# Two value tiles projected before the first keys, and ScalarE issuing two heads of the last key stacks

## The edit

- SP's queue loads x tiles 0 and 1, then Wv in three pieces of 128 rows, and only then x tiles 2 and 3 and Wk.
- Tiles 0 and 1 get their inverse deviation one by one. TensorE turns them and at once projects their values into two banks of `ps_s`; ScalarE copies them out, GpSimd adds the bias. The later value projections begin at tile 2.
- Wv is split piece by piece: high parts on ScalarE, low parts of pieces 0 and 1 on VectorE, of piece 2 on GpSimd. The split of Wv in one go, later, is gone.
- The warm-up matmuls go from 12 + 7 to 6 + 2 + 3.
- Of the last four heads' keys (block column 2) ScalarE issues the stacks of two heads, after its ninth staged block; SP issues the other two, and then the stacked queries as before.

```diff
-STD_TILES = ((0, 2), (2, TPH), (TPH, NT))
-WARM_UP = 12
-WARM_AFTER = (0, 7)
+STD_TILES = ((0, 1), (1, 2), (2, TPH), (TPH, NT))
+WARM_UP = 6
+WARM_AFTER = (2, 3)
...
@@ sync
-            for i in range(4):
-                load_x(i)
+            load_x(0)
+            load_x(1)
+            for c in range(KC):
+                sp.dma_start(w_raw[2][:, c], Wv[P * c:P * (c + 1), :]).then_inc(wv_ld[c], DMA)
+            load_x(2)
+            load_x(3)
             load_w(0, Wk, wk_ld[0], 0)
             load_w(1, Wq, wq_ld[0], 0)
...
-            sp.dma_start(w_raw[2][:], Wv.rearrange("(c p) n -> p c n", p=P)).then_inc(wv_ld, DMA)
...
             for c in range(KC):
                 sp.wait_ge(kq_lo, BLOCK_ORDER.index((K1, c)) + 1)
-                for j in range(GH):
-                    stack_k(c, j)
+                for j in range(GH if c < KC - 1 else GH // 2):
+                    stack_k(sp, c, j)
...
@@ gpsimd
+            def split_wv(c):
+                pool.wait_ge(wv_hi, c + 1)
+                nc.gpsimd.tensor_tensor(wv[:, 1, c].bitcast(f32r), w_raw[2][:, c], wv[:, 0, c], ALU.subtract).then_inc(wv_lo[c], 1)
+
             invert_std(0)
             invert_std(1)
-
+            split_wv(KC - 1)
             invert_std(2)
+            invert_std(3)
...
             load_adj(DVE_MASKS)
+            pool.wait_ge(bv_ld, DMA)
+            for t in range(FIRST_TILES):
+                pool.wait_ge(v_first_copied, t + 1)
+                nc.gpsimd.tensor_tensor(v[:, t, :], v[:, t, :], b_v[:], ALU.add).then_inc(v_biased, 1)
...
@@ scalar
+            def split_wv(c):
+                act.wait_ge(wv_ld[c], DMA)
+                nc.scalar.copy(wv[:, 0, c].bitcast(f32r), w_raw[2][:, c]).then_inc(wv_hi, 1)
+
+            def copy_first_v(t):
+                act.wait_ge(v_first, t + 1)
+                nc.scalar.copy(v[:, t, :], ps_s[:, 1 + t, 0:D]).then_inc(v_first_copied, 1)
+
             split_h(0)
+            split_wv(0)
             split_h(1)
+            split_wv(1)
+            split_wv(2)
             split_wk(0)
+            copy_first_v(0)
+            copy_first_v(1)
             split_h(2)
             split_h(3)
...
-            act.wait_ge(wv_ld, DMA)
-            nc.scalar.copy(wv[:, 0].bitcast(f32r), w_raw[2][:]).then_inc(wv_hi, 1)
             for m in range(3, EARLY_BLOCKS):
                 stage_high(m)
+            act.wait_ge(kq_lo, BLOCK_ORDER.index((K1, KC - 1)) + 1)
+            for j in range(GH // 2, GH):
+                stack_k(act, KC - 1, j)
...
@@ vector
-            for i in range(2):
-                for t in range(*STD_TILES[i]):
-                    statistics(t)
-                moments(i)
-                if i == 0:
-                    normalise(0)
-                    normalise(1)
+            statistics(0)
+            moments(0)
+            statistics(1)
+            moments(1)
+            normalise(0)
+            normalise(1)
             split_h(0)
             split_h(1)
+            for c in range(KC - 1):
+                dve.wait_ge(wv_hi, c + 1)
+                nc.vector.tensor_tensor(wv[:, 1, c].bitcast(f32r), w_raw[2][:, c], wv[:, 0, c], ALU.subtract).then_inc(wv_lo[c], 1)
+            statistics(2)
+            statistics(3)
+            moments(2)
             normalise(2)
             normalise(3)
...
-            dve.wait_ge(wv_hi, 1)
-            nc.vector.tensor_tensor(wv[:, 1].bitcast(f32r), w_raw[2][:], wv[:, 0], ALU.subtract).then_inc(wv_lo, 1)
...
-            for t in range(NT - LATE_V):
+            for t in range(FIRST_TILES, NT - LATE_V):
                 move_v(t)
...
@@ tensor
+            def project_first_v(t, n, c):
+                a, b = TERMS[n]
+                pe.wait_ge(h_lo if a else h_hi, t + 1)
+                pe.wait_ge(wv_lo[c] if b else wv_hi, 1 if b else c + 1)
+                last = nc.tensor.matmul(ps_s[:, 1 + t, 0:D], h_tile(a, t)[:, c].bitcast(f32r), wv[:, b, c].bitcast(f32r),
+                                        start=(n == c == 0), stop=(n == len(TERMS) - 1 and c == KC - 1))
+                if n == len(TERMS) - 1 and c == KC - 1:
+                    last.then_inc(v_first, 1)
...
             for t in range(FIRST_TILES):
                 turn_h(t)
                 warm(WARM_AFTER[t])
+            for c in range(KC):
+                for t in range(FIRST_TILES):
+                    project_first_v(t, 0, c)
+                    project_first_v(t, 1, c)
+                for t in range(FIRST_TILES):
+                    project_first_v(t, 2, c)
             for n in LOW_LAST[:-1]:
                 project_first(n, slice(0, FIRST_TILES))
...
-            for t in range(NT - LATE_V - 1):
+            for t in range(FIRST_TILES, NT - LATE_V - 1):
                 project_v(t)
             scores(0)
```

## The program it belongs to

```python
h = relu(layernorm(x))                       # no gain, no bias
q, k, v = heads(h @ Wq + bq), heads(h @ Wk + bk), heads(h @ Wv + bv)
scores = einsum('hqd,hkd->hqk', q, k) / sqrt(32) + beta * adj
scores = where(adj > 0, scores, -9e15)
out = x + merge(einsum('hqk,hkd->hqd', softmax(scores), v))
```

## The kernel as it stood

| what | before |
|---|---|
| time, median of 3 | 233.69 us |
| the profiled execution: time, and span of its slowest core | 233.97 us, 232.2 us |
| PE (matmul) busy | 225.9 us, 97% |
| DVE (VectorE) busy | 195.2 us, 84% |
| ACT (ScalarE) busy | 186.9 us, 81% |
| POOL (GpSimd) busy | 100.1 us, 43% |
| chain that ended last | PE 94%, DMA 3%, SP's queue 1% |
| granted TensorE clock | 0.997 to 1.0 of full speed on all cores |

### Its profile

One profiled execution on the slowest core, in us unless ns is written; L12 is line 12 of the kernel. 1 busy time (PEld: TensorE's weight loads), 2 busy tenths in 40 slices (PEclk: granted clock), 3 DMA queues, 4 the chain that ended last, 5 costly groups with the idle time before them and its releaser, 6 DMA issues.

```text
span 232.2 us, 5577 instructions; the slowest of 8 cores (231.0 to 232.2 us)
## 1 busy us (share of the span) xinstructions
PE 225.9 (97%) x2048; PEld 182.0 (78%) x2048; DVE 195.2 (84%) x352; ACT 186.9 (81%) x342; POOL 100.1 (43%) x91
## 2 busy tenths in 40 slices
PE   7799999999999999999999999999999999999994
PEld 7687899988877787778877787777877788777883
DVE  2779983659889998999989989899898998989952
ACT  2267320469999999999999999999999999999970
POOL 2123699971279208759700294992000001505060
PEclk9999999999999999999999999999999999999999
DMA  6994499989430200020337954002230000133011
GB/s 131 270 329 151 100 249 241 220 224 220 90 50 0 93 0 3 7 89 1 97 59 162 204 99 112 3 3 42 46 52 3 0 4 2 25 46 70 5 25 45
DMA packets 32567, 20.73 MB, mean 89 GB/s; under 512 B 24662, under 2 KB 28252, under 8 KB 32540
## 3 DMA queue, kind: packets, MB, share of 16 engines
q1 hardware_dynamic: 30572, 15.13, 29.0%
q0 software_dynamic: 1968, 5.25, 8.2%
HBM read 9.31 MB, written 1.57 MB: 47 GB/s over the span
## 4 chain that ended last, share of the span: by engine, by line
PE 94%; DMA 3%; SPq 1%; DVE 0%; issue 0%; ACT 0%; DVEq 0%
PE ps_t L955 38%; PE ps_s L929 19%; PE ps_o L979 18%; PE ps_s L883 7%; DMA w_raw<-in_L_gnn_Wk 3%; PE ps_o L883 3%; PE ps_t L912 3%; PE ps_o L912 3%; PE ps_s L991 2%; PE ps_s L895 1%; SPq L331 1%; PE ps_t L850 1%; DVE x_res L807 0%; PE ps_o L850 0%; ACT wk L515 0%
## 5 line engine op out<-in xcount | busy, mean ns | idle before, releaser
L747 DVE CUSTOM_DVE_ANT_0 prob<-ps_s,mask 128x1024 f32<-128x1024 f32 x96 | 115.3, 1213 | 5.7 <-PE ps_s L929 5.7
L575 ACT ACTIVATE prob<-prob,nmax 128x1024 f32<-128x1024 f32 x96 | 111.1, 1166 | 10.9 <-DVE nmax L747 10.9
L955 PEld LDWEIGHTS ps_t<-ident,prob 128*128 128x128 f32 x768 | 86.6, 141 | 15.8 <-ACT prob L575 8.2
L955 PE MATMUL ps_t<-ident,prob 128*128 128x128 f32 x768 | 97.0, 274 | 0.0
L587 ACT COPY pT<-ps_t 128x512 f32<-128x512 f32 x120 | 65.4, 591 | 7.8 <-PE ps_t L955 7.8
L929 PE MATMUL ps_s<-ks,qs 96*128 96x512 f32 x192 | 62.4, 425 | 0.0
L761 DVE COPY pT<-ps_t 128x512 f32<-128x512 f32 x72 | 49.7, 690 | 13.2 <-PE ps_t L955 10.7
L979 PE MATMUL ps_o<-pT,v 128*32 128x256 f32 x704 | 42.5, 382 | 0.1
L488 POOL TENSOR_SCALAR mask<-adj_t 128x1024 f32<-128x1024 f32 x6 | 21.8, 3640 | 34.7 <-DVE nmax L747 28.1
L979 PEld LDWEIGHTS ps_o<-pT,v 128*32 128x32 f32 x704 | 20.8, 109 | 19.2 <-issue 4.4
L929 PEld LDWEIGHTS ps_s<-ks,qs 96*128 96x128 f32 x192 | 30.8, 190 | 2.3
(11 more groups left out here) (75 smaller groups left out, 161.6 us busy)
## 6 DMA issues: line engine op xcount, KB each, us to landing
ks<-k_stage SPq DMA_DIRECT2D x36, 128.0 KB, 4.5
adj_t<-in_adj POOLq DMA_DIRECT2D x6, 512.0 KB, 3.8
qs<-xb SPq DMA_DIRECT2D x12, 192.0 KB, 3.7
qs<-xb POOLq DMA_DIRECT2D x24, 64.0 KB, 4.0
x_res<-in_x SPq DMA_DIRECT2D x36, 32.0 KB, 2.2
out<-x_res SPq DMA_DIRECT2D x36, 32.0 KB, 1.7
mask<-in_adj SPq DMA_DIRECT2D x2, 512.0 KB, 8.7
xb<-in_x SPq DMA_DIRECT2D x4, 192.0 KB, 3.6
```

Source lines behind the costliest of these rows:

```text
L575: nc.scalar.activation(p[:], p[:], ACT.Exp, bias=nmax[pair % 2][:, s, h:h + 1], scale=-1.0, accum_out=rsum[pair % 2][:, h % GH, h // GH, s ...
L747: nc.vector.tensor_tensor_reduce(out=prob[u % P_SLOTS][:], in0=ps_s[:, b:b + 2, :], in1=mask[t % (2 * PAIR)][:].rearrange("p (a n) -> p a ...
L955: last = nc.tensor.transpose(ps_t[T_BANK[u, half]][:, 0, P * k:P * (k + 1)], prob[u % P_SLOTS][:, cols], ident[:])
```

## Expected

The prediction took TensorE, working almost without a gap from 9.99 us, to bound the kernel. 3.1 us of moved value tiles less a 2.1 us later start saved 1.0 us, giving 232.7 us, range 231.4 to 233.9.

## On the chip

New time over old: 1.019, so slower.

The changed kernel takes 238.88 us (median of 4 runs, 236.17 to 239.12) against 233.85 us for the kernel before (233.69 to 234.13). The ratio is 1.019 with a 95% interval of 1.0161 to 1.0218, so the change makes the kernel 5.0 us slower. Predicted were 232.7 us, 1 us faster. The loss is uneven over the cores: in the profiled execution the mean of the eight spans grew by 2.4 us (231.6 to 234.0), the largest by 5.1 us. And it differs from run to run: in the run of 236.17 us no core's mean clock was under 0.998, in the other three (238.86 to 239.12 us) the slowest core's was 0.986 to 0.990.

A forecast was written before the change was run, and what follows sets the result against it.

The forecast's parts named there:

- That TensorE bounds the kernel from 9.99 us on: From 9.99 us TensorE works almost without a gap to the end, so work moved before then comes off the end.
- Two value tiles leave the late stretch: Two of eight value projections, 1.58 and 1.56 us of the chain, leave TensorE's dense stretch: together 3.1 us.
- The whole stretch starts 2.1 us later: TensorE's dense stretch shifts by 2.1 us; the first keys are done near 16.1 us instead of 13.98.
- the later arrival of Wk: In the fill, Wv's 576 KB ahead at 259 GB/s delays Wk about 2.2 us, to near 11.6 us.
- their normalising, expected to end near 12.5 us: VectorE splits two parts of Wv before tiles 2 and 3, whose normalising may end near 12.5 us, not 9.8.
- Six issues handed to ScalarE bring the last queries 4.6 us earlier: In SP's key stacking from 29.22 us (31 issues, 0.77 us each), handing six to idle ScalarE brings last queries 4.6 us earlier.
- The faster stream shouldn't meet a new wait: At the last stacked queries, coming about 4.6 us earlier, no new wait; later loads, moved 2 us, fit the shift.
- The way to the slow side that was named: In the fill, Wk and tiles 2 and 3 over 4 us late, gaps: 234.8 us; slower by over 0.2%: chance 0.17.

## Afterwards

### Why the prediction was wrong

Expected were 232.7 us, 1.0 us less; measured were 238.88 us, 5.0 us more (ratio 1.019, 1.0161 to 1.0218). The main cause is a new wait on the stacking DMAs. Keys and the last queries are copied into the stacked form by one long run of DMA issues on SP. In the kernel before its end had about 2 us to spare (an estimate): the last issue ended at 60.8 us, the data may have come 1.5 us later, as in the changed kernel, and ScalarE's move of the last late query block, which writes into the buffer that these stacks read, ran at 64.3 us. After the change the last issue ended at 66.3 us. On the slowest core ScalarE waited 2.2 us for the data, TensorE stood still for 2.5 us, and the 32 matmuls behind took 3.62 us instead of 1.93. That such lateness is enough was shown by making it alone: the kernel before with nothing changed but a later start of its key stacks took 239.17 us.

1. **That TensorE bounds the kernel from 9.99 us on, so that work moved ahead of it is saved: right for the kernel before, and wrongly carried over.** A second stream with little slack, SP's issues, ran beside it. The chain before showed SP's queue at 1%; after the change it is 10%.

2. **Two value tiles leave the late stretch, worth 3.1 us: right.** The first scores came at 39.88 us instead of 39.66, with a start that was 3.4 us later, so some 3.1 us had gone from between.

3. **The whole stretch starts 2.1 us later: mis-sized, and for the wrong reason.** It was 3.4 us on core 0 (17.34 instead of 13.98 us) and 3.5 us in the mean of the cores (16.87 instead of 13.32). The sum gave 2.2 us to the later arrival of Wk. Wk came only 1.1 us later (10.55 instead of 9.43 us) and then waited, as two other ways were longer. On TensorE of core 0, the warm-up multiplications and the value matmuls, which began at 9.5 us, lasted until 13.45. On VectorE, the splitting of Wv ahead of the statistics of tiles 2 and 3 came first: their normalising, expected to end near 12.5 us, ended at 14.45 (9.77 before). The chain of waits runs over the first way on two cores and over the second on six. There was no free place of 3 us ahead of Wk to fill, only 1.1 us of idle time and the warm-up. Moving work there exchanged it, at a loss: the first scores came 0.2 us later on core 0 and 0.3 us in the mean of the cores (39.39 instead of 39.05). With the warm-up of before put back (and all key stacks on SP) the stretch began 0.5 us earlier in the mean and the median fell by 1.1 us, with intervals that touch.

4. **Six issues handed to ScalarE bring the last queries 4.6 us earlier: this is the step that failed most.** They came 5.5 us later: 3.3 us since the stacks start later with the dense stretch, and the rest since SP's issues became longer, 1.00 us each instead of 0.77, while ScalarE's six took 9.3 us. The row behind the 4.6 us was cut by its window, too: it shows 31 issues from 29.22 us, where the whole run is 36 issues from 25.37 us, at the same 0.77 us each. In the kernel before, this hand-over alone left the time at 233.90 us and SP busy for 27.3 us with 30 issues instead of 27.8 us with 36 (slowest cores; 27.4 instead of 28.1 us in the mean). The Trainium skill, page "Trainium Kernel Development and Optimization", section "Key Constraints", says that DMAs issued from several engines run on the same 16 DMA engines and interleave, and that issuing from several engines at once only saves the sequencer's issue time. The traces agree that a second issuing engine adds no second stream of its own, but show even less saved than the issue time: of the 4.6 us that the six issues were worth on SP, 0.5 us came back in the kernel before.

5. **"The faster stream shouldn't meet a new wait": wrong, and the experiments show that this is the main part of the loss.** The moved tiles let the units (scores, softmax and products of a head and a row tile) run at nearly the old absolute times (first scores 0.2 us later), while the start of the stacks moved by 3.3 us. That the lateness is the cause was shown by making it alone: the kernel before, with only the start of its key stacks held back until the seventh projected block was staged, so that its last queries were issued 5.3 us later on its slowest core, took 239.17 us (ratio 1.022, 1.0176 to 1.0264), with a slow product of 3.64 us on that core. Taking away its worst part points the same way: the changed kernel with the last queries on GpSimd took 235.87 us in the median (235.51 to 238.39), without a hole near 65 us in the profiled run; the same move in the kernel before changed nothing (233.91 us). Who issues the keys is second: with all key stacks back on SP the changed kernel took 239.92 us, with the same wait.

6. **The way to the slow side that was named** (Wk and x over 4 us late, gaps in the fill, 234.8 us) was not what happened: Wk was 1.1 us late, tiles 2 and 3 were late for VectorE's order of work, and the loss arose 50 us further on.

On core 0 the loss adds up by the times of the same TensorE steps in both kernels. The last late projection of queries starts 0.2 us later (57.59 instead of 57.36). The scores behind it start 1.1 us later (65.47 instead of 64.38): here ScalarE and VectorE had waited 1.1 and 1.2 us for stacked keys, so 0.9 us are most likely that wait, which no run took away alone. The first product with the values starts 3.5 us later (68.70 instead of 65.22), 2.4 us of it new, behind the wait for the last queries. It takes 1.7 us longer (3.62 instead of 1.93). Together these are 5.2 us, and the spans differ by 5.1. Only cores 0 and 6 of this execution had the slow product (3.62 and 3.13 us); on the others, without it, the spans were 231.2 to 234.1 us. So most cores lost nothing to 2.9 us, and the slow product made 1.7 us of the loss on the slowest. Of the 2.0 us that stay with the last queries on GpSimd, 0.9 us (4.0 - 3.1) and 1.0 us are seen on its slowest core as the later start and a wait for the first keys; this split was read from one trace and not tested by a run of its own.

### What to carry to other kernels

When work is moved ahead of a dense stretch, all that is triggered inside the stretch moves back by the full shift, while its consumers don't: look for the DMA stream with the least slack, and subtract the shift from it, before counting a gain. Idle time ahead of a stretch is only usable from the moment at which the moved work's operands exist, and only if no other engine's work for the stretch is put behind it. Here the first operands of tile 0 were there at 8.0 us and those of tile 1 at 9.1, of the 10 us ahead of the stretch, and the splitting of Wv pushed the normalising of the next tiles back. And a long run of DMA issues is a resource of its own, even where the page puts its queue at 1% of the chain; a second issuing engine may give back little of it.

### What the runs showed of the hardware

DMA issues got longer where several engines issued and the DMA engines were full. In the kernel after, SP's key stacks took 0.58 us each at the shortest and 2.27 at the longest, and ScalarE's 1.5 us in the median:

```profile
L330 SPq DMA_DIRECT2D ks<-k_stage x30: 582/654/2267, 28.7 to 58.1; - x30
L330 ACTq DMA_DIRECT2D ks<-k_stage x6: 578/1500/2464, 35.4 to 42.6; - x6
```

The columns are shortest, median and longest in ns, then first and last start in us. SP's first ones, from 28.7 to 30.6 us, took 0.6 us each, with GpSimd issuing too and the DMA engines at a share of 0.50. Most of the long ones fall between 32 and 45 us, where GpSimd (to 40.5 us) or ScalarE (35.4 to 44.7 us) issued too and the share was 0.96 to 1.01. Two long ones stand outside it, of 1.54 us at 46.7 and 2.10 us at 51.4. Whether the other engines' issues or the full DMA engines lengthen them was not separated.

On core 0 of the kernel after, TensorE's clock turned a wait of 2.5 us into a loss of over 4 us. Ahead of the fall it had stood still for 2.52 us; the granted clock of 65 to 70 and 70 to 75 us was then 0.88 and 0.78 of full speed, and the 32 matmuls took 3.62 us instead of 1.93, a factor of 1.9, the lower of its two levels, 1.2 instead of 2.4 GHz. In the kernel before with late key stacks, 3.91 us of standing still were followed by 0.70 and 0.62 on core 2, but 3.80 us on core 1 by the full clock (1.00 and 1.00) and a product of 1.93 us. So the length of the pause alone doesn't tell whether the clock falls, and cores of one execution differ by it. The Trainium skill, page "TensorE: Matmul & The Clock Gate", section "What's actually happening", gives 1.2 GHz for the idle state and 2.4 GHz for the busy one; the trace agrees, with the factor of 1.9 between the two durations of the product.
